# Graph network, three weighted layers: adjacency blocks taken back and forth, five of them kept in their buffers

**Profiler page.** How to read it: one execution, slowest core, us unless ns; L and a number is a source line. 1 busy time by engine, 2 the same in 40 slices (tenths; PEclk the granted TensorE clock), 3 DMA queues, 4 the chain that set the end, 5 groups by cost and what they waited for, 6 DMA issues and landing times.

```text
span 2589.6 us, 35751 instructions
## 1 busy us (share of the span) xinstructions
PE 1754.5 (68%) x12044; PEld 1102.8 (43%) x12044; DVE 1286.0 (50%) x3794; ACT 542.7 (21%) x1672; POOL 1204.6 (47%) x1287
## 2 busy tenths in 40 slices
PE   2889986898994667777674555655578655555554
PEld 1666653555653344444442333333345333333332
DVE  4776645933555456556543545554533234333431
ACT  2666751212432111122120000000012100000000
POOL 1000000000003777777746777777710277777775
PEclk6788887999997798889986766666679666666665
DMA  5465559795997244444433111111125211111111
GB/s 153 188 240 180 226 207 340 317 396 218 321 316 195 64 138 132 122 123 146 131 115 105 26 26 26 26 26 26 26 98 200 76 27 28 28 28 28 28 28 21
DMA packets 128393, 333.16 MB, mean 129 GB/s; under 512 B 75592, under 2 KB 82864, under 8 KB 108093
## 3 DMA queue, kind: packets, MB, share of 16 engines
q1 hardware_dynamic: 87665, 289.20, 32.1%
q0 software_dynamic: 40608, 42.35, 8.3%
HBM read 154.83 MB, written 176.62 MB: 128 GB/s over the span
## 4 chain that ended last, share of the span: by engine, by line
POOL 43%; PE 22%; issue 17%; DVE 8%; DMA 7%; ACT 2%; SPq 1%; POOLq 0%; ACTq 0%; DVEq 0%
POOL msgs L776 43%; PE sum_ps L1266 7%; PE tab_ps L1243 4%; DMA table_t65a<-table_two 2%; DMA dense_w<-dense_w_d 2%; PE tab_ps L1495 1%; PE tab_ps L1379 1%; PE sum_ps L1618 1%; PE tab_ps L1594 1%; PE sum_ps L1379 1%; PE tab_ps L1596 1%; DVE under_mark L1684 1%; DVE cell_hot L1771 1%; SPq L636 1%; PE sum_ps L1442 1%
## 5 line engine op out<-in xcount | busy, mean ns | idle before, releaser
L1442 PE MATMUL sum_ps<-hot,msgs 128*64 128x200 f32 x2496 | 732.9, 461 | 500.9 <-DMA msgs<-table_t,rows_now 206.4
L1442 PEld LDWEIGHTS sum_ps<-hot,msgs 128*64 128x64 f32 x2496 | 436.7, 187 | 742.9 <-DMA msgs<-table_t,rows_now 223.5
L776 POOL DMA_INDIRECT msgs<-table_t65a,rows_now x416 | 400.0, 962 | 670.0 <-DMA table_t65a<-table_blk 543.5
L776 POOL DMA_INDIRECT msgs<-table_t,rows_now x416 | 392.7, 944 | 286.1 <-DMA table_t<-table_blk 159.6
L776 POOL DMA_INDIRECT msgs<-table_t65b,rows_now x416 | 392.8, 944 | 159.0 <-issue 125.9
L2040 DVE TENSOR_SCALAR hot<-aux_ps,rel_now,w_now 128x200 f32<-128x200 f32 x832 | 340.1, 476 | 2.7
L1243 PE MATMUL tab_ps<-cell_hot,src_hot 64*128 64x50 bf16 (+1 forms) x3522 | 176.6, 241 | 56.4 <-DVE cell_hot L1771 48.3
L2054 DVE TENSOR_TENSOR acc<-acc,sum_ps 64x200 f32 (+1 forms) x78 | 27.5, 353 | 347.0 <-PE sum_ps L1442 342.4
L1243 PEld LDWEIGHTS tab_ps<-cell_hot,src_hot 64*128 64x128 bf16 x3522 | 155.2, 117 | 98.2 <-DVE cell_hot L1771 71.8
L1266 PE MATMUL sum_ps<-dense_w,x_nm 125*64 125x256 f32 (+1 forms) x1300 | 188.0, 409 | 0.4 <-DVE x_nm L1789 0.4
L2037 DVE TENSOR_SCALAR hot<-aux_ps,rel_now 128x200 f32<-128x200 f32 x416 | 145.0, 416 | 1.1 <-DVE rel_now L2025 0.2
(11 more groups left out here) (244 smaller groups left out, 2486.9 us busy)
## 6 DMA issues: line engine op xcount, KB each, us to landing
dense_w<-dense_w_d SPq DMA_DIRECT2D x24, 3200.0 KB, 13.1
dense_w_d<-dense_w SPq DMA_DIRECT2D x12, 3200.0 KB, 11.0
table_t65b<-table_blk SPq DMA_DIRECT2D x25, 924.0 KB
table_t65b<-table_blk SPq DMA_DIRECT2D x25, 896.0 KB
dense_c_d<-dense_c SPq DMA_DIRECT2D x12, 1600.0 KB, 14.5
cnt_in<-dense_c_d SPq DMA_DIRECT2D x12, 1600.0 KB, 7.4
table_t65a<-table_blk SPq DMA_DIRECT2D x13, 924.0 KB
table_t65a<-table_blk SPq DMA_DIRECT2D x13, 896.0 KB
```

The source lines that it names most:

```text
L776: pool.indirect_dma_start(out=msgs[:, u, j, :], out_offset=None, in_=table[:, :], in_offset=bass.IndirectOffsetOnAxis(ap=rows_now[:, u, j: ...
L1442: last = pe.matmul(sum_ps[u][0:D, 0:WIN], msgs[:, u, j, :], hot[:, u, j, :], start=(j == 0), stop=(j == TILE - 1))
```

**Old kernel.**

| what | value |
|---|---|
| time, median of 3 | 2591.97 us (2586.64 to 2600.03) |
| the profiled execution | 2591.47 us, its span 2589.6 us |
| granted TensorE clock, mean over the span | 0.782 |
| PE / DVE / ACT / POOL busy in the span | 68% / 50% / 21% / 47% |
| loads of adjacency blocks into dense_w | 24 of 3200 KB, 2 of 700 KB |
| median from issue of such a load to landing | 13.1 us |
| layer two, first aggregation | at 392.9 us |
| layer three, first aggregation | at 529.2 us |
| PE in layers two and three, idle until a block had landed | 27.3 us, 4 times |

**Reference program.**

```python
def gin_layer(x, src, dst, ew, w1, b1, w2, b2):
    msg = x[src] * ew[:, None]
    agg = jax.ops.segment_sum(msg, dst, num_segments=x.shape[0])
    h = agg + x
    h = jax.nn.relu(h @ w1 + b1)
    return h @ w2 + b2

h = relu(gin_layer(x, ..., w11, b11, w12, b12))
h = relu(gin_layer(h, ..., w21, b21, w22, b22))
h = gin_layer(h, ..., w31, b31, w32, b32)
x = _layernorm(x + h)
# then, unchanged: a relational network (65 edge types, 2 layers), a GCN, a relational network (8 types)
```

**Modification.** Layer one is as it was. Layer two takes the groups from 12 down to 0, and layer three from 0 up to 12. Groups 12 and 11 of layer two are read from the buffers in which layer one left them, and groups 0, 1 and 2 of layer three from those in which layer two had them; the other 21 blocks are loaded. Since groups and node blocks of 125 don't meet at their edges, a group of the descending layer completes other node blocks, up to three instead of two, and the bank holds them from another column. In SyncE's program the load of the weights now stands behind the second load of the list, and the wait for the degrees stands ahead of it.

```diff
@@ -371,9 +371,39 @@
 
             return g % 2
 
-        def dense_slot(n):
-
-            return (n + 1) % 3
+        def group_of(m):
+
+            return NDG - 1 - (m - NDG) if m // NDG == 1 else m % NDG
+
+        def blocks_at(m):
+
+            if m // NDG != 1:
+                return blocks_of(group_of(m))
+            g = group_of(m)
+            return range(-(-DG * g // BLK), min(NB, -(-DG * (g + 1) // BLK)))
+
+        def nodes_at(m):
+
+            n = len(blocks_at(m))
+            first = (3 if n < 3 else 2) * BATCH
+            return aux_ps[1][0:BLK, first:first + D * n]
+
+        def tile_of(m):
+
+            if m < NDG:
+                return dense_w[dense_in(m)]
+            if m < 2 * NDG:
+                return dense_w[(m - NDG) % 3]
+            return dense_w[(0, 2, 1)[(m - 2 * NDG) % 3]]
+
+        loads = [m for m in range(NDG + 2, 3 * NDG) if not 2 * NDG <= m < 2 * NDG + 3]
+
+        def loads_until(m):
+
+            return len([k for k in loads if k <= m and tile_of(k) is tile_of(m)])
+
+        def slot_of(m):
+            return [n for n in range(3) if dense_w[n] is tile_of(m)][0]
 
         def columns(tile, g, rows=128):
             return tile[0:rows, 0:NB * width(g)].rearrange("p (a d) -> p a d", d=width(g))
...
@@ -595,18 +625,17 @@
             sp.wait_ge(sem("degrees_made"), NBATCH)
             sp.dma_start(deg_d.rearrange("(c j x) -> j c x", c=NBATCH, x=4),
                          degree[:, :, :, :].rearrange("j c h x -> j c (h x)")).then_inc(sem("scratch_out"), 16)
-            for n in range(2 * NDG):
-                slot = dense_slot(n)
-                seen = NDG - 1 if n < 2 else NDG if n == 2 else NDG + n - 2
-                sp.wait_ge(sem("agg_even"), seen)
-                sp.wait_ge(sem("agg_odd"), seen)
-                g = n % NDG
+            for m in loads:
+                if m > NDG + 2:
+                    sp.wait_ge(sem("agg_even"), m - 2)
+                    sp.wait_ge(sem("agg_odd"), m - 2)
+                g = group_of(m)
                 size = NB * width(g)
-                sp.dma_start(dense_w[slot][:, 0:size], aw_d[128 * g:128 * (g + 1), 0:size])\
-                  .then_inc(sem("w_loaded", slot), 16)
-                if n == 2:
+                sp.dma_start(tile_of(m)[:, 0:size], aw_d[128 * g:128 * (g + 1), 0:size])\
+                  .then_inc(sem("w_loaded", slot_of(m)), 16)
+                if m == NDG + 3:
+                    sp.wait_ge(sem("scratch_out"), 64)
                     load_w65(0)
-                    sp.wait_ge(sem("scratch_out"), 64)
                     sp.dma_start(dinv[:, :], deg_d[0:N].rearrange("(b p) -> p b", p=BLK),
                                  allow_slow_non_contiguous=True).then_inc(sem("degree_in"), 16)
             sp.wait_ge(sem("mean_made"), 1)
...
@@ -1249,15 +1278,15 @@
 
             def agg(m, first, end):
 
-                p, g = m // NDG, m % NDG
-                tile = dense_w[dense_in(g) if p == 0 else dense_slot(m - NDG)]
+                p, g = m // NDG, group_of(m)
+                tile = tile_of(m)
                 for a in range(first, end):
                     if a == 0:
                         if p == 0:
                             pe.wait_ge(sem("evicted"), UPG * g + units_of(g))
                         else:
-                            slot = dense_slot(m - NDG)
-                            pe.wait_ge(sem("w_loaded", slot), 16 * ((m - NDG) // 3 + 1))
+                            if m in loads:
+                                pe.wait_ge(sem("w_loaded", slot_of(m)), 16 * loads_until(m))
                             pe.wait_ge(sem("nm_kept"), NDG * p)
                         if m >= 2:
                             pe.wait_ge(sem("top"), m - 1)
...
@@ -1278,22 +1307,24 @@
                   .then_inc(sem("hidden"), 1)
 
             def gin_out(m):
-                p, g = m // NDG, m % NDG
+                p, g = m // NDG, group_of(m)
                 f = gin_w1[p].shape[1]
                 pe.wait_ge(sem("hidden_relu"), m + 1)
                 pe.matmul(post_ps[0:D, DG:DG + real(g)], gin_w2[p][:, :], hidden_s[0:f, 0:real(g)])\
                   .then_inc(sem("gin_out"), 1)
 
             def turn_out(m):
-                g = m % NDG
+                g = group_of(m)
                 pe.wait_ge(sem("out_kept"), m + 1)
                 if 0 < m <= 2 * NDG:
                     pe.wait_ge(sem("nm_kept"), m)
                 if m > 2 * NDG:
                     pe.wait_ge(sem("pair_x"), g)
-                for n, b in enumerate(blocks_of(g)):
-                    last = pe.transpose(aux_ps[1][0:BLK, 3 * BATCH + D * n:3 * BATCH + D * (n + 1)],
-                                        cols_of(h_fm, b), ident[0:D, 0:D])
+                if not blocks_at(m):
+                    pe.sem_inc(sem("out_turned"), 1)
+                    return
+                for n, b in enumerate(blocks_at(m)):
+                    last = pe.transpose(nodes_at(m)[:, D * n:D * (n + 1)], cols_of(h_fm, b), ident[0:D, 0:D])
                 last.then_inc(sem("out_turned"), 1)
 
             def turn_pair(g, done, bank, first):
...
@@ -1783,15 +1814,17 @@
                                   fm_group(x_fm if p == 0 else h_fm, g), ALU.add).then_inc(sem("top"), 1)
 
             def keep_nodes(m):
-                p, g = m // NDG, m % NDG
-                n, first = len(blocks_of(g)), blocks_of(g)[0]
+                p, g = m // NDG, group_of(m)
                 dve.wait_ge(sem("out_turned"), m + 1)
+                if not blocks_at(m):
+                    dve.sem_inc(sem("nm_kept"), 1)
+                    return
+                n, first = len(blocks_at(m)), blocks_at(m)[0]
                 dve.tensor_copy(turned[p + 1][:, first:first + n, :],
-                                aux_ps[1][0:BLK, 3 * BATCH:3 * BATCH + D * n].rearrange("p (n d) -> p n d", d=D))\
-                   .then_inc(sem("nm_kept"), 1)
+                                nodes_at(m).rearrange("p (n d) -> p n d", d=D)).then_inc(sem("nm_kept"), 1)
 
             def keep_out(m):
-                g = m % NDG
+                g = group_of(m)
                 dve.wait_ge(sem("gin_out"), m + 1)
                 dve.scalar_tensor_tensor(out=fm_group(h_fm, g), in0=post_ps[0:D, DG:DG + real(g)],
                                          scalar=gin_b2[2][:, :], in1=fm_group(x_fm, g),
```

**Forecast.** Layer two was taken as bound first by its loads, then by VectorE's side work. An earlier end of the long wait (8.4 us) plus 6 us behind it made 14.4 us saved: 2577.5 us, range 2570 to 2587.

**After the run.** The kernel now needs 0.62% less time.

| what | before | after |
|---|---|---|
| time, median of 13 runs each | 2594.89 us | 2577.93 us (2569.0 to 2583.58) |
| ratio, 95% interval | | 0.9938, 0.9923 to 0.9953 |
| the profiled execution / its span | 2591.47 / 2589.6 us | 2576.19 / 2574.4 us |
| granted TensorE clock, mean over the span | 0.782 | 0.790 |

A forecast was written before the change was run, and what follows sets the result against it.

The forecast's parts named there:

- Three of the five spared loads bring nothing: Layer three: it runs without a wait for a block, so the three loads spared there bring nothing of themselves.
- The long wait ends 8.4 us earlier: Layer two, wait before group 8: its load, first behind the weights, lands near 426 instead of 434.3; 8.4 us gained.
- A further 6 us behind the wait: Layer two behind the long wait: nine full groups left, narrow group and one side-work portion less; 6 us taken.
- Group 12 starts at about 384 us, and groups 10 and 9 follow on their loads: Start of layer two: groups 12 and 11 start at about 384 from buffers, 10 and 9 follow on two loads.
- The gain at the front (9 us earlier): Start of layer two: starting 9 us earlier is the 8.4 us gain seen from the other end, not added.
- Layer three keeps its length: Layer three: its duration stays unchanged, and it only moves up by the 14.4 us forecast for layer two.
- The rival, about 1 us of waiting in each of 21 loaded groups: Layers two and three: loads keep taking 16.9 us, end near 2598 us; no own chance given, slower overall 0.04.

**Why the prediction was right in its time, with two terms and one step off.**

The time after, 2577.93 us, was forecast as 2577.5, but that it came within 0.4 us is luck: errors cancel, and the base has moved. The kernel before now has a median of 2594.89 us instead of 2591.97, so what was measured as saved is 17.0 us (12.2 to 20.0) and what was forecast is 14.4. In layer two 8.4 + 6 us were forecast, and the profiles show 6.6 + 7.3 = 13.9, with 1.2 more in layer three; the remaining 2 us are less than the scatter of the unchanged code.

The main cause: in layer two TensorE has one group less to do after its long wait for a block, and the wait ends earlier. With the two blocks at the start of layer two loaded again, and so with three loads ahead of the weights (700 + 3200 + 3200 KB), the time from layer two's first load to layer three was 143.4 us instead of 134.4, and the kernel took 2586.5 us. So 9.0 of the 13.9 us come from the two groups that need no load. The other 4.9 us come from the order alone, which puts the block of 700 KB among those loaded ahead of the weights (148.3 us before, 143.4 with it). These shares come from one profiled execution of each kernel. The medians of whole executions, 2594.9, 2586.5 and 2577.9 us, give 8.5 us to the two groups and 8.4 to the order, whose share is the less certain one (4.9 to 13.5).

Rows that the steps below rest on: the timeline of PE before, then after, and stretches of the kernel before (core time, busy time of the engines, granted clock, DMA share, GB/s).

```profile
519.82 0.70 PE L1277 MATMUL post_ps<-both_s,gin_w 128*128 128x256 f32 x2 [0.28 <-DVE both_s L1782]
...
526.41 0.67 PE L1277 MATMUL post_ps<-both_s,gin_w 128*128 128x53 f32 x2 [2.98 <-DVE both_s L1782]
...
529.16 9.45 PE L1266 MATMUL sum_ps<-dense_w,x_nm 125*64 125x256 f32 x58 [0.36 <-DVE x_nm L1789]
```

```profile
505.11 0.70 PE L1306 MATMUL post_ps<-both_s,gin_w 128*128 128x256 f32 x2
```

```profile
398.00:404.00 6.00, 5.74 (x46) 3.20 (x44) 2.48 (x5) 0.85 (x2) 0.00 (x0) 0.98 1.01 435
404.00:410.00 6.00, 5.18 (x42) 3.15 (x38) 5.66 (x11) 0.85 (x2) 0.00 (x0) 1.00 1.07 286
...
523.00:529.00 6.00, 2.03 (x19) 1.38 (x15) 4.86 (x17) 0.82 (x3) 0.00 (x0) 0.63 0.98 422
```

- *Three of the five spared loads bring nothing.* Right. With layer three's blocks loaded again the stretch took 134.6 us and layer three 104.5 us, both as with them kept, and the kernel 2580.6 us.
- *The long wait ends 8.4 us earlier, as one block less stands ahead of the weights; it stays long, some 15 us.* The mechanism is right, and the wait took 16.4 us. The size was over-estimated: 6.2 us on the clock of the profile (434.31 to 428.07), 6.6 from the first load's issue. A block was priced at 8.5 us from two landings, at 392.9 and 410.0. The second of them fell among the first pieces of the weights: the queue moved 435 GB/s from 398 to 404 us and 286 from 404 to 410, where nearly all packets were small ones (1921 of 1969 under 512 bytes). At 435 GB/s a block of 3200 KB takes some 7.5 us (an estimate), and with a third full load ahead of the weights the wait did end 7.3 us later. The Trainium skill's page "Perfetto Trace Analysis", section "DMA Instruction — HWDGE (DVE, Sync)", says that the DMA engines may start on a transfer while its descriptors are still being generated, above all when more are generated than the buffer holds. That the instruction with the weights therefore occupies SyncE for as long as the queue takes them in is inferred from it, and the traces agree: from the first load's issue to the end of the weights' it took 32.0 and 32.7 us with three full blocks ahead of the weights, 26.5 with 7100 KB and 25.5 with two full blocks. The load behind them then landed 16.9 us after its issue before and 17.1 after, so the gain lies in SyncE's being held for less time.
- *A further 6 us behind the wait.* 7.3 us measured. The size was nearly right, its reason only partly. I had taken 6 between a portion of VectorE's side work, about 8 us, and the narrow group (the last, of 53 nodes) at 3. It is mainly a place in TensorE's own sequence of groups: the first group behind the wait took 8.8 us, of which the end gives back 1.2, since the last group is now a full one. That is the time from the product of the last group but one to layer three, 9.3 us before (519.82 to 529.16) and 10.5 after (505.11 to 515.61). The narrow group at the end was nearly as dear as a full one: with ten full groups behind the wait, instead of nine and the narrow one, the stretch took 95.8 us against 94.9. Its price of 3 us left out that TensorE waited 3.0 us for VectorE there. With the counting left out on both sides the gain behind the wait was still 5.8 us, and the whole 13.1.
- *Group 12 starts at about 384 us, and groups 10 and 9 follow on their loads.* It started at 381.8, and group 10 had to wait 3.9 us. That wait cost nothing, as everything ahead of group 8 ends before the long wait does.
- *The gain at the front (9 us earlier) doesn't add to the gain at the wait.* Right, and it is the step that kept one gain from being counted twice: the first wait of 9.5 us has gone, 3.9 us stand ahead of the third group in its place, and all that it brought by itself is that TensorE stands before the long wait at 411.7 us instead of 417.6.
- *Layer three keeps its length.* Wrong by 1.2 us (105.7 us before, 104.5 after). Its first 58 matmuls took 8.07 us instead of 9.45, at a granted clock of 0.83 instead of 0.70. Before, TensorE had stood still for 3.0 us just ahead of layer three, ahead of the narrow group's product, waiting for VectorE's larger side steps, and its granted clock from 523 to 529 us was 0.63. Now a full group covers these steps and 0.5 us of the wait is left. In all five kernels with the narrow group at the front layer three took 104.5 to 104.8 us. It was not seen that the order of the groups also moves which engine is late at the seam of the layers.
- *The rival, about 1 us of waiting in each of 21 loaded groups.* It didn't come: behind the long wait no group of either layer waited for a block. Two groups' time, some 15 us, was enough for a load of a block where the weights and the degrees were not in the queue; with VectorE's counting left out, and the groups so at their shortest, one wait of 0.3 us was seen.

**What to carry to other kernels.**

When a queue is held up once by a slow piece of work, what counts is not the bytes spared but the groups that can run before the hold-up without a load of their own: such a group shortens what is left behind the wait by about its whole length (8.2 us here). One whose block must be loaded ahead of the hold-up wins little: it took 8.0 us off the work behind and put the end of the wait off by 7.3. A small block is the cheapest to have ahead of it. Loads spared in a stretch that is paced by its computation, as layer three is here, brought nothing in time. To price an item ahead of such a hold-up, measure from the first issue to the end of the wait and from there to the end of the stage, not the sum of the waits: here waits fell by 7.0 us and the stage by 13.9.

**What the runs showed of the hardware.**

The 65 weights, 2 x 1040 KB in pieces of 256 bytes, pass much more slowly than a block of 3200 KB. Stretches of the changed kernel: core time, busy time of the engines, granted clock, DMA share and GB/s; the first has blocks alone, the second the weights, the third their end and the degrees, the fourth the last of the degrees and the start of the next blocks, the last these blocks.

```profile
386.00:392.00 6.00, 5.36 (x46) 4.04 (x46) 5.66 (x11) 0.99 (x3) 0.00 (x0) 1.00 0.99 417
...
404.00:410.00 6.00, 6.00 (x46) 3.72 (x46) 5.31 (x10) 1.32 (x3) 0.00 (x0) 1.00 1.14 151
410.00:416.00 6.00, 1.70 (x14) 0.85 (x10) 5.69 (x12) 0.38 (x1) 0.00 (x0) 1.00 1.15 107
416.00:422.00 6.00, 0.00 (x0) 0.00 (x0) 4.15 (x7) 0.00 (x0) 0.00 (x0) 0.50 0.79 206
422.00:428.00 6.00, 0.00 (x0) 0.00 (x0) 0.00 (x0) 0.00 (x0) 0.00 (x0) 0.50 0.95 410
```

The DMA engines are full in all of the first three (a share of 0.99 and more), at 417 GB/s and then at 151 and 107. In the last two TensorE stands still and its granted clock is 0.50, the 1.2 GHz level; the 8 matmuls behind the wait then take 1.97 us where the same 8 take 1.08 us at the full clock (414.12 in the kernel with the weights behind the third load). The Trainium skill's page "TensorE: Matmul & The Clock Gate", section "What's actually happening", says that the throttled clock is the default and that activity releases it. The rows agree: 0.50 while TensorE stood still, still 0.50 from 428 to 431 us, when it had just set in again, and 1.00 from 434 to 440.

Also unexpected was the scatter of what no kernel here changes: from the end of layer three to the end of the kernel the profiled executions took 1947.6 to 1958.0 us. A gain of 14 us is safe in the medians and in marks within the stage, not in two single spans.
